# A recommender tower on one core: ten tables by one-hot products and sixteen gathered, padded tables, packed pair weights, and the layers of tiles 0 and 1 together

### What does this kernel compute?

```python
e = jnp.stack([tbl_f[ids[:, f]] for f in range(26)], axis=1)    # 512 x 26 x 128
sd = jnp.einsum('bfd,bd->bf', e, dense)                         # 26 products with dense
ss = jnp.einsum('bfd,bgd->bfg', e, e)
pairs = ss[:, iu, ju]                                           # 325, above the diagonal
h = jnp.concatenate([dense, sd, pairs, dense], axis=1)          # 512 x 607
h = jnp.maximum(h @ W_top1 + b_top1, 0.0)                       # 607 x 512
h = jnp.maximum(h @ W_top2 + b_top2, 0.0)                       # 512 x 256
y = h @ W_top3                                                  # 256 x 1
```

### Which lines change?

- Table 9 moves from the gathered tables to the products: ten products, sixteen gathered tables in four groups of four, 64 gathers.
- The tables looked up by product are padded with zero rows to a multiple of 128 on the host, so there is no partial chunk; all masks are made by VectorE in one form (ScalarE made the ones of partial chunks before), and the table loads are two DMAs instead of three.
- The ids of the ten product tables are a separate input, loaded in three DMAs; the ids for the gathers are loaded from ScalarE's queue.
- The weights of layer 1 for the pairs are packed on the host in the order of the pairs, one DMA instead of one for each run of rows; the memset of them goes.
- Layers 1 to 3 run once for tiles 0 and 1 together (256 columns), then for tile 2 and for tile 3. Layer 1 does its dense parts first.
- The order of the jobs changes, and the turns write to the Gram buffers.

```diff
+P = 128
+BY_PRODUCT = (0, 12, 13, 22, 23, 24, 25, 11, 10, 9)
+
+
+def pair_places(n):
+
+
+    rects = [(g, min(g + 3, n - 1)) for g in range(0, n - 1, 3)]
+    starts = [0]
+    for g0, g1 in rects:
+        starts.append(starts[-1] + (g1 - g0) * (n - 1 - g0))
+    rows = []
+    for k, (g0, g1) in enumerate(rects):
+        for g in range(g0, g1):
+            rows.append(starts[k] + (g - g0) * (n - 1 - g0) + g - g0)
+    return rects, starts, rows
+
+
+def dlrm_tower(nc, dense_t, ids, ids_q, tables, w1d_in, w1p_in, b1_t, w2, b2_t, w3_t, out):
...
-    BY_PRODUCT = [f for f in (0, 12, 13, 22, 23, 24, 25, 11, 10) if tables[f].shape[0] <= 10 * P and tables[f].shape[0] % P]
+    Q = len(BY_PRODUCT)
+    CHUNKS = [tables[f].shape[0] // P for f in BY_PRODUCT]
+    BEFORE = [sum(CHUNKS[:n]) for n in range(Q + 1)]
+    MAXC = max(CHUNKS)
+    SIZES = sorted(set(CHUNKS))
     GATHERED = [f for f in range(F) if f not in BY_PRODUCT]
     GROUP = 4
     GROUPS = [GATHERED[i:i + GROUP] for i in range(0, len(GATHERED), GROUP)]
     NG = len(GROUPS)
-
-    def full(f):
-        return tables[f].shape[0] // P
-
-    def chunks(f):
-
-        return [P] * full(f) + [tables[f].shape[0] % P]
-
-    MAXC = max(len(chunks(f)) for f in BY_PRODUCT)
-    SIZES = sorted({tables[f].shape[0] for f in BY_PRODUCT})
+    assert all(g[-1] - g[0] == len(g) - 1 for g in GROUPS)
+
+    HI_CUTS = (0, 2, MAXC)
+    LO_CUTS = (0, 2, 6, MAXC)
...
+    OBUF = 10
...
+    MLPS = ((0, 2), (2, 3), (3, 4))
...
-        product 0, product 1, flip 0.0, product 2, product 3, flip 0.1, flip 0.2, product 4,
-        product 5, flip 0.3, flip 0.4, product 6, flip 1.0, flip 1.1, product 7, flip 1.2,
-        flip 1.3, product 8, gram 0.0, gram 0.1, flip 1.4, gram 0.2, gram 0.3, gram 1.0, flip 2.0,
-        gram 1.1, gram 1.2, flip 2.1, flip 2.2, turn 0, gram 1.3, layer1 0.0, layer1 0.1, flip 2.3,
-        flip 2.4, layer2 0, gram 2.0, turn 1, layer3 0, flip 3.0, layer1 1.0, gram 2.1, layer1 1.1,
-        gram 2.2, gram 2.3, layer2 1, flip 3.1, turn 2, layer3 1, flip 3.2, layer1 2.0, flip 3.3,
-        flip 3.4, layer1 2.1, gram 3.0, gram 3.1, gram 3.2, gram 3.3, layer2 2, turn 3, layer3 2,
-        layer1 3.0, layer1 3.1, layer2 3, layer3 3
+        product 0, product 1, flip 0.0, product 2, product 3, flip 0.1, product 4, flip 0.2,
+        product 5, flip 0.3, product 6, flip 1.0, product 7, flip 1.1, product 8, flip 1.2,
+        product 9, flip 1.3, gram 0.0, gram 0.1, gram 0.2, gram 0.3, flip 2.0, gram 1.0, gram 1.1,
+        turn 0, gram 1.2, gram 1.3, flip 2.1, turn 1, layer1 0.0, layer1 0.1, flip 2.2, flip 2.3,
+        layer2 0, gram 2.0, gram 2.1, gram 2.2, gram 2.3, layer3 0, flip 3.0, turn 2, layer1 1.0,
+        layer1 1.1, flip 3.1, layer2 1, layer3 1, flip 3.2, flip 3.3, gram 3.0, gram 3.1, gram 3.2,
+        gram 3.3, turn 3, layer1 2.0, layer1 2.1, layer2 2, layer3 2
...
-        pairs = sb("pairs", [P, KC * P])
-        pairs_t = sb("pairs_t", [P, KC, P])
-        h1 = sb("h1", [P, H1B, P])
-        h2 = sb("h2", [P, H2B, P])
+        pairs = sb("pairs", [P, 2, KC * P])
+        pairs_t = sb("pairs_t", [P, KC, 2 * P])
+        h1 = sb("h1", [P, H1B, 2 * P])
+        h2 = sb("h2", [P, H2B, 2 * P])
...
-            return z_ps[:] if t < TILES - 1 else gram_ps[:, (t + 1) % GBUF, 0]
...
+            return gram_ps[:, t % GBUF, 0, 0:KC * P]
+
+        def columns(m):
+            t0, t1 = MLPS[m]
+            return (t1 - t0) * P
...
-            sp.dma_start(index[:], ids.rearrange("(t p) f -> p t f", p=P)).then_inc(index_loaded, 16)
-            for n, f in enumerate(BY_PRODUCT):
-                if n >= IBUF:
-
-                    if n > IBUF:
-                        sp.wait_ge(offset_ready, n - IBUF)
-                    else:
-                        sp.wait_ge(first_offset_ready, 1)
-                    sp.wait_ge(last_onehot_ready, n - IBUF + 1)
-                sp.dma_start(id_row[:, n % IBUF, :], ids_t[f:f + 1, :].to_broadcast([P, B]))\
-                  .then_inc(id_row_loaded[n], 16)
-                if n >= RBUF:
-
-                    sp.wait_ge(hi_ready, parts_before(n - RBUF + 1))
-                    sp.wait_ge(lo_ready, parts_before(n - RBUF + 1))
-                for i, (part, dst) in enumerate(parts(f, table[:, n % RBUF])):
-                    sp.dma_start(dst, part).then_inc(table_loaded[n][i], 16)
-                if n == 3:
-                    sp.dma_start(dense[:], dense_t).then_inc(dense_loaded, 16)
-            sp.dma_start(w1d[:, 0, :], w1[0:P, :]).then_inc(w1d_loaded, 16)
-            sp.dma_start(w1d[:, 1, :], w1[P + PAIRS:, :]).then_inc(w1d_loaded, 16)
-            sp.wait_ge(w1p_zeroed, 1)
-            for first, to, count in weight_runs():
-                sp.dma_start(w1p[to % P:to % P + count, to // P, :], w1[first:first + count, :])\
-                  .then_inc(w1p_loaded, 16)
+            def load_ids(part, n0, n1):
+                sp.dma_start(id_row[:, n0:n1, :],
+                             ids_q[n0:n1, :].rearrange("(o n) b -> o n b", o=1).to_broadcast([P, n1 - n0, B])) \
+                  .then_inc(id_row_loaded[part], 16)
+
+            def load_table(n):
+                whole = tables[BY_PRODUCT[n]].rearrange("(p c) d -> p c d", c=CHUNKS[n])
+                for i in range(HIS):
+                    c0, c1 = HI_CUTS[i], min(HI_CUTS[i + 1], CHUNKS[n])
+                    sp.dma_start(table[:, n % RBUF, c0:c1, :], whole[:, c0:c1, :]).then_inc(table_loaded[n][i], 16)
+
+            load_ids(0, 0, 1)
+            load_table(0)
+            load_table(1)
+            load_ids(1, 1, 3)
+            load_table(2)
+            sp.dma_start(dense[:], dense_t).then_inc(dense_loaded, 16)
+            load_ids(2, 3, Q)
+            for n in range(RBUF, Q):
+                sp.wait_ge(hi_ready, HIS * (n - RBUF + 1))
+                sp.wait_ge(lo_ready, LOS * (n - RBUF + 1))
+                load_table(n)
+            sp.dma_start(w1d[:], w1d_in.rearrange("(k p) n -> p k n", p=P)).then_inc(w1d_loaded, 16)
+            sp.dma_start(w1p[:], w1p_in.rearrange("(c p) n -> p c n", p=P)).then_inc(w1p_loaded, 16)
...
-            nc.vector.memset(w1p[:], 0.0).then_inc(w1p_zeroed, 1)
-            nc.vector.memset(pairs[:, RECT0[-1]:], 0.0).then_inc(pairs_padded, 1)
+            nc.vector.memset(pairs[:, :, RECT0[-1]:], 0.0).then_inc(pairs_padded, 1)
+            nc.vector.memset(gram_ps[:], 0.0).then_inc(gram_ps_zeroed, 1)
...
+            def make_low_part(n, i):
+                c0, c1 = LO_CUTS[i], min(LO_CUTS[i + 1], CHUNKS[n])
+                if i == 0 and n >= TBUF:
+                    dve.wait_ge(onehot_used, BEFORE[n - TBUF + 1])
+                dve.wait_ge(hi_ready, HIS * n + (1 if i == 0 else 2))
+                nc.vector.tensor_tensor(table_lo[:, n % TBUF, c0:c1, :], table[:, n % RBUF, c0:c1, :],
+                                        table_hi[:, n % TBUF, c0:c1, :].bitcast(fp32),
+                                        ALU.subtract).then_inc(lo_ready, 1)
+
+            def make_onehots(n, c0, c1):
+                dve.wait_ge(offset_ready, n + 1)
                 for c in range(c0, c1):
-                    done = full_before(n) + c
+                    done = BEFORE[n] + c
                     if done >= OBUF:
-
-                        dve.wait_ge(onehot_used, uses_before_full(done - OBUF + 1))
+                        dve.wait_ge(onehot_used, done - OBUF + 1)
                     nc.vector.tensor_scalar(onehot[:, done % OBUF, :], offset[:, n % IBUF, :],
                                             float(c), None, ALU.is_equal).then_inc(onehot_ready, 1)
...
+                    make_onehots(a, 0, 2)
+                    make_low_part(a, 0)
+                    make_onehots(a, 2, 4)
+                    make_low_part(a, 1)
+                    make_onehots(a, 4, 6)
+                    make_low_part(a, 2)
+                    make_onehots(a, 6, CHUNKS[a])
...
+            act.dma_start(index[:], ids.rearrange("(t p) f -> p t f", p=P)).then_inc(index_loaded, 16)
...
-            def make_last_onehot(n, f):
-
-                k = tables[f].shape[0] % P
-                if n:
-                    act.wait_ge(last_onehot_ready, n)
-                nc.scalar.activation(gap[0:k, :], id_row[0:k, n % IBUF, :], ACT.Abs,
-                                     bias=minus_row[0:k, size_of(f), 1:2]).then_inc(gap_ready, 1)
-                act.wait_ge(gap_ready, n + 1)
-                if n >= TBUF:
-                    act.wait_ge(onehot_used, chunks_before(n - TBUF + 1))
-                nc.scalar.activation(last_onehot[0:k, n % TBUF, :], gap[0:k, :], ACT.Relu, scale=-1.0,
-                                     bias=1.0).then_inc(last_onehot_ready, 1)
...
+            act.wait_ge(row_ready, len(SIZES))
+            make_offset(0)
+            make_high_part(0)
+            make_offset(1)
...
-                    found = runs(GROUPS[b])
-                    for i, f, k in found:
```

(159 more changed lines are left out.)

192 lines of the change are left out of this document (64 added, 128 removed).

### Where does the old version spend its time?

How to read it: one execution, slowest core, us unless ns; L and a number is a source line. 1 busy time by engine, 2 the same in 40 slices (tenths; PEclk the granted TensorE clock), 3 DMA queues, 4 the chain that set the end, 5 groups by cost and what they waited for, 6 DMA issues and landing times.

```text
span 124.0 us, 3586 instructions
## 1 busy us (share of the span) xinstructions
PE 97.8 (79%) x1492; PEld 81.6 (66%) x1492; DVE 54.7 (44%) x145; ACT 66.7 (54%) x126; POOL 81.8 (66%) x78
## 2 busy tenths in 40 slices
PE   5679999908999960089997555699999996849993
PEld 5547887707788840077885444599889874839891
DVE  4199896993899790017870050051101520105011
ACT  4089899998769992047573153332461273403320
POOL 3889998897788788787997777777777875000000
PEclk9995999997799999558999999559999999999999
DMA  2899998679269534521101222212121212000000
GB/s 51 251 316 350 360 348 281 176 224 279 61 186 302 152 106 121 165 73 42 45 24 42 57 60 56 56 49 62 42 69 48 67 44 64 0 5 5 5 3 1
DMA packets 9584, 14.40 MB, mean 116 GB/s; under 512 B 2869, under 2 KB 5439, under 8 KB 9567
## 3 DMA queue, kind: packets, MB, share of 16 engines
q1 hardware_dynamic: 7391, 9.70, 25.1%
q0 software_dynamic: 2176, 4.46, 13.1%
HBM read 14.15 MB, written 0.00 MB: 114 GB/s over the span
## 4 chain that ended last, share of the span: by engine, by line
POOL 64%; issue 18%; PE 11%; DMA 4%; POOLq 1%; DVE 0%; ACT 0%
POOL rows L282 64%; PE z_ps L559 2%; PE gram_ps L520 2%; DMA rows<-tbl,index 2%; PE h_ps L571 2%; DMA index<-ids 2%; PE z_ps L571 1%; PE h_ps L559 1%; POOLq L93 1%; PE z_ps L554 1%; PE h_ps L554 1%; PE flip_ps L583 0%; PE h_ps L583 0%; DVE h L366 0%; PE gram_ps L537 0%
## 5 line engine op out<-in xcount | busy, mean ns | idle before, releaser
L282 POOL DMA_INDIRECT rows<-tbl,index x68 | 80.7, 1187 | 21.6 <-issue 20.4
L318 DVE TENSOR_SCALAR onehot<-offset 128x512 fp32r<-128x512 f32 x73 | 28.3, 433 | 13.5 <-PE z_ps L492 9.6
L427 ACT ACTIVATE et<-flip_ps 128x512 f32<-128x512 f32 (+2 forms) x24 | 19.6, 895 | 17.3 <-PE flip_ps L500 17.2
L500 PE MATMUL flip_ps<-ident,rows 128*128 128x128 f32 x68 | 11.6, 297 | 15.0 <-DMA rows<-tbl,index 15.0
L500 PEld LDWEIGHTS flip_ps<-ident,rows 128*128 128x128 f32 x68 | 8.3, 150 | 17.8 <-issue 17.2
L488 PE MATMUL h_ps<-onehot,table_hi 128*128 128x512 f32 x41 | 18.4, 449 | 1.5 <-DVE onehot L318 1.5
L492 PE MATMUL h_ps<-onehot,table_lo 128*128 128x512 f32 x41 | 18.2, 443 | 0.3 <-DVE table_lo L305 0.2
L520 PE MATMUL gram_ps<-et 128*26 128x26 f32 x1024 | 12.8, 194 | 5.7 <-issue 5.4
L520 PEld LDWEIGHTS gram_ps<-et 128*26 128x26 f32 x1024 | 10.9, 105 | 8.0 <-issue 7.1
L305 DVE TENSOR_TENSOR table_lo<-table,table_hi 128x256 fp32r<-128x256 f32 (+4 forms) x27 | 14.2, 553 | 2.2 <-ACT table_hi L377 1.8
L377 ACT ACTIVATE table_hi<-table 128x256 fp32r<-128x256 f32 (+4 forms) x27 | 12.7, 547 | 4.1 <-DMA table<-tbl 4.1
(11 more groups left out here) (57 smaller groups left out, 115.8 us busy)
## 6 DMA issues: line engine op xcount, KB each, us to landing
id_row<-ids_t SPq DMA_DIRECT2D x9, 256.0 KB, 4.4
table<-tbl SPq DMA_DIRECT2D x5, 448.0 KB, 3.7
table<-tbl SPq DMA_DIRECT2D x4, 320.0 KB, 5.4
table<-tbl SPq DMA_DIRECT2D x9, 128.0 KB, 4.1
rows<-tbl,index POOLq DMA_INDIRECT x68, 3.4
w1d<-w SPq DMA_DIRECT2D x2, 256.0 KB, 4.8
w2s<-w SPq DMA_DIRECT2D x1, 512.0 KB, 7.1
dense<-dense_t SPq DMA_DIRECT2D x1, 256.0 KB, 5.4
```

Of the source, the lines that this page charges most:

```text
L282: nc.gpsimd.indirect_dma_start(rows[:, t, g * GROUP + i, :], None, tables[f], bass.IndirectOffsetOnAxis(index[:, t, f:f + 1], 0)).then_inc ...
L318: nc.vector.tensor_scalar(onehot[:, done % OBUF, :], offset[:, n % IBUF, :], float(c), None, ALU.is_equal).then_inc(onehot_ready, 1)
L427: copy = nc.scalar.activation(et[:, a * P:(a + 1) * P, f + 1:f + 1 + k].rearrange("p b f -> p f b"), flip_ps[:, (NG * a + b) % JBUF, i * P ...
L500: flip = nc.tensor.transpose(flip_ps[:, n % JBUF, i * P:(i + 1) * P], rows[:, a, b * GROUP + i, :], ident[:])
```

### How long did it take before?

| what | before |
|---|---|
| time, median of 3 runs (lowest to highest) | 129.42 us (128.77 to 130.82) |
| span of the profiled execution | 124.0 us |
| TensorE busy | 97.8 us (79%) |
| VectorE busy | 54.7 us (44%) |
| ScalarE busy | 66.7 us (54%) |
| GpSimd busy | 81.8 us (66%) |
| share of GpSimd in the chain that ended last | 64%, and 18% "issue" |

### What happened to the run time?

The kernel now needs 6.0% less time.

| what | before | after |
|---|---|---|
| time, median (lowest to highest) | 129.12 us (128.77 to 130.82) | 121.73 us (120.93 to 123.61) |
| ratio of the times, 95% interval | | 0.9395 (0.9314 to 0.9477) |
| span of the profiled execution | 124.0 us | 119.3 us |
| TensorE / VectorE / ScalarE busy | 97.8 / 54.7 / 66.7 us | 99.5 / 59.0 / 56.8 us |
| gathers: count, busy, mean | 68, 80.7 us, 1187 ns | 64, 64.3 us, 1005 ns |

A forecast was written before the change was run, and what follows sets the result against it. The prediction took GpSimd's string of gathers, then TensorE's tail, to bound the kernel: 5.0 us off for four gathers, 0.7 back for lag, 0.3 off the tail, 4.6 us in all, so 124.8 us, range 122.3 to 129.0.

The forecast's parts named there:

- the string of gathers: GpSimd's gathers from first to last, 0.94 us each plus 0.30 us between, said to set the time with TensorE's tail behind.
- Four fewer gathers at 1.24 us take 5.0 us off: On GpSimd, 64 gathers instead of 68 shorten the string by 5.0 us; the last lands near 100.7 us.
- I expect tile 0's Gram products near 63 us: On TensorE, tile 0's Gram products begin near 63 us instead of 66.1, the tenth product fitting into a 7.1 us wait.
- 37 us of work from there to the last flip: TensorE's Gram tiles, layers, flips and turns after tile 0's Gram products begin: 37 us, ending near 101; 0.7 us lag allowed.
- The 256 columns save no TensorE time: Running layers for two tiles together on 256 columns was said to save no time on TensorE.
- Tail 0.3 us shorter: TensorE's work behind the last gather: dense parts ahead of the wait for pairs save 0.4 us; 0.3 us counted off.
- The way to the other side: VectorE paces products past 66 us or larger early loads stretch gathers: about 129.5 us, 133 if both; slower given 0.07.

### Why the forecast gain was too small

The forecast took 4.6 us off, 124.8 us; the kernel takes 121.73 us, 7.4 us less than before. Direction and bound before the change were right, the size was not. The step that failed is the one that ties the time after to the string of gathers, shortened by four gathers of unchanged length. The main cause of the gain is another part of the change, the padding of the product tables: it takes away most of the time for which gathers were held, and done alone it brings the kernel before to 118.2 us.

- **"The string of gathers bounds the kernel": right before, not after.** GpSimd had 64% of the chain of waits before and has none after; TensorE has 78%.
- **"Four fewer gathers at 1.24 us take 5.0 us off; the last lands near 100.7 us": this step failed.** The last gather was issued at 88.5 us, where before it was 103.25. The term that was missing is the stretching: the 68 gathers of before took 16.5 us more than 944 ns apiece, the 64 of after 3.9 us more. The forecast saw gathers of 2 to 4 us, put them down to the load phase, and carried them over unchanged, even as a risk that could grow. And the four gathers it counted bring nothing: with one extra gather put into each tile of the kernel after, 68 again, it took 121.5 us.
- **Why the span came out as forecast and the time did not.** 4.6 us off the profiled span of 124.0 us is 119.4 us, and 119.3 us were measured; but the time was counted from the median, 129.42 us, and before usually takes about 127 us of span. The kernel after does not follow before's string of gathers, short or long: TensorE bounds it. That the span fits so well is in part luck, of the two errors on TensorE told below. No trace shows one of the slower executions of before, so where they lose their 3 us or so isn't known.
- **The main cause of the gain is the padding of the product tables.** With the tables padded and nothing else of the change done, the kernel before took 118.2 us (0.917 of its time); the last gather was issued 8.7 us earlier, and only the gather at the memset of the Gram buffers stayed above 1.73 us. As far as shown, what matters of the padding is VectorE's part: with the last chunk's low part split over 32 and 96 partitions in the kernel after, and loads and ScalarE's work left alone, nine gathers of 2.1 to 5.6 us came back and the time rose to 141.3 us. The split also makes three short instructions out of one, and three on 128 partitions were not tried, so the count of instructions is not ruled out there.
- **How the gathers are held, as far as the traces show it.** A gather that begins while VectorE is in a back-to-back run with such a partial instruction in it can be held over several instructions, and ends 0.12 or 0.81 to 0.82 us behind the end of one of them. This end is often a gap on VectorE, but not always: five of the nine held gathers with the split low part, and two of the ten of before, were let go while VectorE went on without a gap. The Trainium skill, page "SBUF — State Buffer", section "Who interferes with whom", says that VectorE and GpSimd share a pair of ports, and that a VectorE instruction in a mode that uses both ports and a GpSimd instruction block each other: whichever issues first keeps the pair for the whole instruction. Its section "A bandwidth-pool intuition that's wrong (but worth ruling out)" gives VectorE's end plus about 115 ns for the blocked one. The 0.12 us agree with that; the page has no 0.81 us. A hold over one instruction is seen in the kernel after, too, where all tables are on 128 partitions: a gather of 1.36 us ended 0.82 us behind one subtract of 0.67 us. But the page tells of one instruction, and of no count of partitions: here runs of six masks on 128 partitions let gathers of 0.97 and 1.09 us through, and the long holds went over several instructions. Why is open.
- **"I expect tile 0's Gram products near 63 us": 56.4 us**, since rows came earlier and no product waited.
- **"37 us of work from there to the last flip, which ends near 101": 43.6 us, to 99.98.** The two errors nearly cancelled, which is luck. TensorE was as tight as said, and that is why 14.7 us on the gathers bring only 5.4 us at the last group's flip (105.84 to 100.48). Of the excess, at most 3.4 us is the clock: the granted clock was 0.5 (1.2 GHz) from 71.0 to 74.5 us and from 88.1 to 91.5 us, 6.8 us that would be at least 3.4 us at the full clock (an estimate). The first stretch has the first four dense matmuls of 256 columns (2.04 us, the same form later 1.03 us), the second all of layer 3 on 256 columns (1.9 us).
- **"The 256 columns save no TensorE time": consistent with the runs, not shown by itself.** With padding, the tenth product and the new order up to the Gram products, but the layers one tile at a time in nearly the old order, the kernel took 111.37 us. From the first Gram product to the last flip it needed 34.1 us, the kernel after 43.6. After puts all three layers of tile 2 ahead of the last flip; the faster kernel leaves half of layer 1, layer 2 and layer 3 of that tile, 4.3 us of work there, for behind it, and yet its tail is no longer (16.1 us from tile 3's first Gram product to the end, 16.5 in after). The faster kernel also had the full clock throughout, where after had half the clock for 6.8 of the 43.6 us. Which share is the order's, which the grouping's, and what the masks and loads of after add, was not separated.
- **"Tail 0.3 us shorter": 0.5 us longer from tile 3's first Gram product to the end** (16.08 us before, 16.54 after); the dense parts did go ahead of the wait, but the granted clock was 0.5 (1.2 GHz) from 108.6 to 112.0 us, and the first twelve pair matmuls of the last layer 1 took 2.39 us where the next twelve took 1.50.
- **The way to the other side (VectorE pacing ten products past 66 us, or larger loads stretching the gathers) did not happen.** VectorE's masks rose from 28.3 to 34.5 us of busy time, 6.2 us where about 8 had been counted, and never paced the end; the gathers shrank instead of growing.

### What carries over to other kernels?

If gathers on GpSimd differ in length, lay them beside VectorE's timeline before blaming the loads: a length that ends a fixed time behind a VectorE instruction (here 0.12 or 0.81 us) is a hold, and it can go when VectorE's instructions are changed. Padding a tile to all 128 partitions can be worth more than the work it adds, even on an engine that bounds nothing (here 118.2 us against 128 to 129 us). A forecast should say which execution its rows come from: here the profiled one was about 3 us shorter than the median. A change of many parts should be tried one part at a time: here the padding alone gave more than the whole (118.2 us against 121.73), and with the tenth product and its order it reached 111.37 us, so that the rest of the change gave about 10 us back, some of it by the clock.

### What did the runs show of the hardware?

- VectorE instructions on 98, 104, 96 or 32 partitions inside a back-to-back run went with gathers of 1.9 to 6.8 us in three kernels (9 gathers in before, 7 with the low part moved, 9 with it split in the kernel after); the same runs on 128 partitions with gathers of at most 1.73 us. Why the count of partitions matters was not found.
- Every gather that was held long in before and with the low part split ended 0.12 or 0.81 to 0.82 us behind the end of a VectorE instruction, also where VectorE's next instruction followed without a gap (7 of these 19).
- The count is not the only trigger: beside a memset of 128x2048 in PSUM (1.76 us) with a two-input add right behind it, the gather took 2.87 us in before, 3.53 us with padding alone, and 2.81 us with padding and ten products; it ended 0.81 us behind the add each time. The change moves this memset ahead of the first gather.
- A hold can go over two tables' work (one gather of 6.80 us). Moving one 278 ns instruction forward for each table made the kernel 4% slower (133.43 us), with the gathers 24.0 us above 944 ns apiece where before had 16.5.
